# Attention on one core: the tensor engine's side work moved into the slots between the heads' scores, and the operands stacked in two pairs of heads

**Profile.** How to read it: one execution, slowest core, us unless ns; L and a number is a source line. 1 busy time by engine, 2 the same in 40 slices (tenths; PEclk the granted TensorE clock), 3 DMA queues, 4 the chain that set the end, 5 groups by cost and what they waited for, 6 DMA issues and landing times.

```text
span 3742.0 us, 79130 instructions
## 1 busy us (share of the span) xinstructions
PE 3087.6 (83%) x28105; PEld 2072.9 (55%) x28168; DVE 2885.2 (77%) x7872; ACT 1429.9 (38%) x2690; POOL 1330.4 (36%) x868
## 2 busy tenths in 40 slices
PE   6889888888888888888658888888888888888888
PEld 3334343343434334343247777777777777777777
DVE  3556656656665755666379999999999999999997
ACT  0444445444444544444323233233233333332332
POOL 0566646656565655656511111111111111111110
PEclk8999999999999999999879999999999999999999
DMA  2110111111011011011010000000000000000000
GB/s 55 36 36 22 34 35 31 25 37 35 19 38 36 21 35 36 24 31 36 20 36 3 2 2 3 2 2 2 3 2 2 3 2 2 2 3 2 2 3 4
DMA packets 60358, 67.84 MB, mean 18 GB/s; under 512 B 23090, under 2 KB 33231, under 8 KB 59999
## 3 DMA queue, kind: packets, MB, share of 16 engines
q1 hardware_dynamic: 60190, 65.56, 7.0%
HBM read 10.45 MB, written 4.19 MB: 4 GB/s over the span
## 4 chain that ended last, share of the span: by engine, by line
DVE 34%; issue 12%; PE 3%; DVEq 1%; ACT 0%; DMA 0%; SPq 0%; ACTq 0%
DVE ranks L1176 5%; DVE row_hot L1270 4%; DVE sided L1263 4%; DVE vals L1278 4%; DVE tops L1171 4%; DVE place L1189 2%; DVE block_hot L1251 2%; PE weight_ps L988 2%; DVE match L1194 1%; DVE best L1184 1%; DVE coded L1205 1%; DVE expert L1226 1%; DVE cand L1179 1%; DVE choice L1218 0%; PE up_ps L1000 0%
## 5 line engine op out<-in xcount | busy, mean ns | idle before, releaser
L663 DVE TENSOR_REDUCE maxima<-wide 128x1 f32<-128x768 f32 (+6 forms) x704 | 686.8, 1025 | 415.9 <-PE wide L389 413.9
L556 ACT ACTIVATE probs<-score 128x512 f32<-128x512 f32 (+3 forms) x1536 | 707.4, 490 | 697.0 <-PE score L416 370.0
L594 POOL TENSOR_TENSOR sums<-sums,probs 128x2048 f32<-128x2048 f32 (+3 forms) x256 | 776.1, 3032 | 118.1 <-ACT probs L556 94.7
L413 PE MATMUL score<-stack 98*128 98x512 f16 (+3 forms) x1536 | 506.8, 348 | 114.8 <-ACT probs L556 103.3
L988 PE MATMUL weight_ps<-sided,row_hot 128*128 128x64 f16 x8192 | 353.7, 203 | 288.1 <-DVE row_hot L1270 144.9
L1058 ACT ACTIVATE vals<-inner_ps 128x512 f32<-128x512 f32 x512 | 306.1, 598 | 669.4 <-PE inner_ps L975 669.4
L1102 POOL CAST ranksf<-ranks 128x128 f32<-128x128 uint32 x64 | 22.4, 350 | 1508.6 <-DVE ranks L1176 1508.6
L387 PE MATMUL wide<-stack 96*128 96x512 f16 (+3 forms) x1536 | 432.3, 357 | 127.1 <-DMA stack<-parts 96.9
L988 PEld LDWEIGHTS weight_ps<-sided,row_hot 128*128 128x128 f16 x8192 | 306.7, 104 | 370.1 <-DVE vals L1278 166.4
L975 PE MATMUL inner_ps<-xT,down 128*128 128x128 f32 x4096 | 479.5, 278 | 0.7 <-ACT vals L1058 0.7
L1000 PE MATMUL up_ps<-up,vals 128*128 128x128 f32 x4096 | 476.6, 278 | 0.0
(11 more groups left out here) (119 smaller groups left out, 3596.5 us busy)
## 6 DMA issues: line engine op xcount, KB each, us to landing
stack<-parts SPq DMA_DIRECT2D x768, 64.0 KB, 2.0
out_dram<-result SPq DMA_DIRECT2D x64, 64.0 KB, 1.5
down<-in_downT_dram SPq DMA_DIRECT2D x1, 2048.0 KB, 9.9
stack<-neg_parts SPq DMA_DIRECT2D x64, 8.0 KB, 1.8
x_next<-in_xT_dram SPq DMA_DIRECT2D x8, 116.0 KB
x_here<-in_xT_dram SPq DMA_DIRECT2D x8, 116.0 KB
peT<-in_peT_dram SPq DMA_DIRECT2D x1, 512.0 KB, 5.6
peb<-in_pe_dram SPq DMA_DIRECT2D x1, 512.0 KB, 6.7
```

Of the source, the lines that this page charges most:

```text
L413: mm = nc.tensor.matmul(e[:, 0:w], ks[0:EXACT + PARTS, h, P * kt:P * (kt + 1)], qs[0:EXACT + PARTS, h, q0:q0 + w], start=True, stop=not di ...
L556: nc.scalar.activation(probs[u % RING][:, h, 0:w], score[h % 2][:, 0:w], ACT.Exp)\
L594: nc.gpsimd.tensor_tensor(dst, dst, src, ALU.add).then_inc(pool_sums, 1)
L663: nc.vector.tensor_reduce(maxima[:, heads[0]:heads[0] + n, qt], src, AX_X, ALU.max)\
```

**Old kernel.**

| | before |
|---|---|
| median of 3 runs | 3752.89 us (3752.16 to 3757.0) |
| profiled execution, its own time | 3743.79 us |
| span of its profile | 3742.0 us |
| PE busy | 3087.6 us (83%) |
| DVE busy | 2885.2 us (77%) |
| ACT busy | 1429.9 us (38%) |
| POOL busy | 1330.4 us (36%) |

**Task.**

```python
# x (8, 32, 32, 29): 8 images of 1024 positions; D = 128, 16 heads of 32
h = x @ W_tok + positions
xh = einsum('bsi,hoi->bhso', h, Wl) + bl            # folded into Wq, Wk, Wv by the kernel
Q, K, V = xh @ Wq, xh @ Wk, xh @ Wv                 # per head, 32 columns each
A = softmax(where(causal, -inf, Q K^T))             # (8, 16, 1024, 1024)
h = layernorm(h + cat(A V) @ Wo.T + bo)
h = layernorm(h + ffn(h))                           # product keys, top 8 of 64 x 64 experts, 8 heads
```

**Modification.**

1. The mix of a unit stands behind head 1 of the next unit's scores, instead of behind head 3, and the last mix of a group behind head 1 of the next group's first unit.
2. The projections of q, k, v and the embedding are cut into halves and the output map into its eight tiles, and each part stands behind one head's scores. The q and k projections begin in unit 10 instead of at the end of unit 11, the first total moves from unit 10 to the last slot of unit 11, the second from unit 0 to unit 1.
3. The maxima stand behind heads 0, 2 and 3 from the last slot of unit 2 to that of unit 9, in place of units 4 to 10; in the group that has the output map, behind every head from unit 4 to unit 9. The transpose of the maxima stands behind head 0 of unit 10.
4. The 24 stacking DMAs are issued as 12 for heads 0 and 1 and then 12 for heads 2 and 3, with a semaphore for each pair; the pieces of maxima are reordered by pair, so that the first ten need the first pair only.
5. ScalarE and VectorE take their shares of this work at the matching slots. ScalarE copies v behind head 0 of unit 1 and rounds q behind head 0 and k behind head 3 of unit 11.

No matmul, activation, reduction or DMA is added or removed by the schedule; only their order on the engines differs.

```diff
--- before.py
+++ after.py
@@ -45,26 +45,36 @@
 
 UNITS = [(c, kt) for c in range(SEQ // CHUNK) for kt in range((c + 1) * CHUNK // P)]
 
-PIECES = [(qt, tuple(range(h, h + n))) for qt in range(QT)
-          for n in ((4, 4, 2, 2, 1, 1, 1, 1)[qt],) for h in range(0, HG, n)]
-
-PIECE_SLOTS = {4: 3, 5: 4, 6: 4, 7: 4, 8: 3, 9: 2, 10: 2}
-
-
-
-TOTAL1_AT = 0
-VALUES_AT = 1
-PROJECT_AT = 11
-ROWS_AT = 10
-TOTAL0_AT = 10
-OUT_AT = 1
-DEVIATE_AT = OUT_AT + 1
-SCALE_AT = OUT_AT + 2
-
-
-def pieces_at(u):
-    first = sum(n for v, n in PIECE_SLOTS.items() if v < u)
-    return PIECES[first:first + PIECE_SLOTS.get(u, 0)]
+PAIRS = 2
+PIECES = [piece for p in range(PAIRS)
+          for piece in [(qt, (2 * p, 2 * p + 1)) for qt in (2, 3)] + [(qt, (0, 1, 2, 3)) for qt in (0, 1) if p]
+          + [(qt, (h,)) for qt in range(4, QT) for h in (2 * p, 2 * p + 1)]]
+FIRST_OF_PAIR = (0, 10)
+
+
+MIX_SLOT = 1
+VALUES_AT = ((0, 2), (0, 3))
+VALUES_COPIED = (1, 0)
+TOTAL1_AT = (1, 2)
+OUT_GROUP = 0
+OUT_AT = ((1, 3), (2, 0), (2, 2), (2, 3), (3, 0), (3, 2), (3, 3), (4, 0))
+DEVIATE_AT = (6, 3)
+SCALE_AT = (7, 0)
+EMBED_GROUP = GROUPS - 2
+EMBED_AT = ((1, 3), (2, 0))
+ROWS_AT = (10, 0)
+Q_AT = ((10, 2), (10, 3))
+Q_ROUNDED = (11, 0)
+K_AT = ((11, 0), (11, 2))
+K_ROUNDED = (11, 3)
+TOTAL0_AT = (11, 3)
+PIECE_SLOTS = [(2, 3)] + [(u, h) for u in range(3, 10) for h in (0, 2, 3)]
+PIECE_SLOTS_OUT = [(4, 2), (4, 3)] + [(u, h) for u in range(5, 10) for h in range(HG)]
+
+
+def piece_at(g, at):
+    slots = PIECE_SLOTS_OUT if g == OUT_GROUP else PIECE_SLOTS
+    return PIECES[slots.index(at)] if at in slots else None
 
 
 def unit_span(c, kt):
...
@@ -261,16 +277,17 @@
             n, _gm, par = ahead_of(b, g, 2)
             if b is not None:
                 sp.wait_ge(score_full, 48 * (GROUPS * b + g + 1))
-            for part in range(PARTS):
+            for pair in range(PAIRS):
                 for i, plan in enumerate((Q_STACK, K_STACK)):
-                    if part == 0:
-                        sp.wait_ge(rounded, 2 * n + i + 1)
-                    else:
-                        wait_read(sp, *using(b, g, operand(b, g, i), last))
-                    for row in [r for r in range(len(plan)) if plan[r] == part]:
-                        for h in range(HG):
-                            sp.dma_start(stack[par][i][HD * row:HD * row + HD, h, :],
-                                         parts[i][HD * h:HD * h + HD, part, :]).then_inc(stacked[par], 16)
+                    for part in range(PARTS):
+                        if pair == 0 and part == 0:
+                            sp.wait_ge(rounded, 2 * n + i + 1)
+                        elif pair == 0:
+                            wait_read(sp, *using(b, g, operand(b, g, i), last))
+                        for row in [r for r in range(len(plan)) if plan[r] == part]:
+                            for h in (2 * pair, 2 * pair + 1):
+                                sp.dma_start(stack[par][i][HD * row:HD * row + HD, h, :],
+                                             parts[i][HD * h:HD * h + HD, part, :]).then_inc(stacked[par][pair], 16)
 
         def stack_rows(b, g, last):
 
...
@@ -338,43 +355,47 @@
...
         def max_scores(b, g, piece, last):
 
             qt, heads = piece
             buf, k = using(b, g, ("max",) + piece, last)
             _n, _gm, par = ahead_of(b, g, 1)
-            if piece == PIECES[0]:
-
-                pe.wait_ge(stacked[par], STACK_INC * (1 + same_parity_before(b, g, 1)))
+            for pair in range(PAIRS):
+                if piece == PIECES[FIRST_OF_PAIR[pair]]:
+                    pe.wait_ge(stacked[par][pair], STACK_INC * (1 + same_parity_before(b, g, 1)))
             wait_empty(pe, buf, k)
             qs, ks = stack[par]
             width = P * (qt + 1)
...
@@ -443,60 +464,66 @@
                                       start=True, stop=True)
             mm.then_inc(wide_full[buf], 1)
 
-        def out_map(b, g, last):
+        def out_map(b, g, tiles, last):
 
             buf, k = loop_use(b, g, "out", last)
             image = image_of(b, g)
-            wait_empty(pe, buf, k)
-            pe.wait_ge(x_here_loaded, 16 * (image + 1))
-            for t in range(QT):
+            if 0 in tiles:
+                wait_empty(pe, buf, k)
+                pe.wait_ge(x_here_loaded, 16 * (image + 1))
+            for t in tiles:
                 if P * t % CHUNK == 0:
                     pe.wait_ge(mixed_free[P * t // CHUNK], 1 + GROUPS * (image + 1))
                 cols = slice(P * t, P * (t + 1))
                 for gm in range(GROUPS):
                     nc.tensor.matmul(wide[buf][:, cols], catT[:, gm, cols], woT[:, gm, :], start=(gm == 0), stop=False)
                 mm = nc.tensor.matmul(wide[buf][:, cols], x_here[:, cols], wtok[:], start=False, stop=True)
-            mm.then_inc(wide_full[buf], 1)
-
-        embed(None, 0, False)
+            if QT - 1 in tiles:
+                mm.then_inc(wide_full[buf], 1)
+
+        embed(None, 0, range(2), False)
         for j in range(3):
-            project(None, 0, j, False)
+            project(None, 0, j, range(2), False)
         for piece in PIECES:
             max_scores(None, 0, piece, False)
         turn_maxima(None, 0, False)
         for j in range(2):
-            project(None, 1, j, False)
+            project(None, 1, j, range(2), False)
 
         def body(b, last):
             for g in range(GROUPS):
                 one, two = not (last and g >= GROUPS - 1), not (last and g >= GROUPS - 2)
+                begun = is_first(b) and g == 0
                 for u in range(len(UNITS)):
-                    todo = list(pieces_at(u)) if one else []
                     for h in range(HG):
+                        at = (u, h)
                         key_scores(b, g, u, h)
-                        if todo:
-                            max_scores(b, g, todo.pop(0), last)
-                    if u >= 1:
-                        mix(b, g, u - 1)
-                    if u == VALUES_AT and one:
-                        project(b, g, 2, last)
-                    if u == TOTAL1_AT and not (is_first(b) and g == 0):
-                        total(b, g - 1, 1, last)
-                    if u == OUT_AT and g == 0 and not is_first(b):
-                        out_map(b, -1, last)
-                    if u == PROJECT_AT and two:
-                        if g == GROUPS - 2:
-                            embed(b, g, last)
-                        project(b, g, 0, last)
-                        project(b, g, 1, last)
-                    if u == ROWS_AT and one:
-                        turn_maxima(b, g, last)
-                    if u == TOTAL0_AT:
-                        total(b, g, 0, last)
-                mix(b, g, len(UNITS) - 1)
+                        if h == MIX_SLOT and u >= 1:
+                            mix(b, g, u - 1)
+                        elif h == MIX_SLOT and not begun:
+                            mix(b, g - 1, len(UNITS) - 1)
+                        if piece_at(g, at) and one:
+                            max_scores(b, g, piece_at(g, at), last)
+                        if at in VALUES_AT and one:
+                            project(b, g, 2, [VALUES_AT.index(at)], last)
+                        if at == TOTAL1_AT and not begun:
+                            total(b, g - 1, 1, last)
+                        if at in OUT_AT and g == OUT_GROUP and not is_first(b):
+                            out_map(b, -1, [OUT_AT.index(at)], last)
+                        if at in EMBED_AT and g == EMBED_GROUP and two:
+                            embed(b, g, [EMBED_AT.index(at)], last)
+                        if at == ROWS_AT and one:
+                            turn_maxima(b, g, last)
+                        if at in Q_AT and two:
+                            project(b, g, 0, [Q_AT.index(at)], last)
+                        if at in K_AT and two:
+                            project(b, g, 1, [K_AT.index(at)], last)
+                        if at == TOTAL0_AT:
+                            total(b, g, 0, last)
             if last:
+                mix(b, GROUPS - 1, len(UNITS) - 1)
                 total(b, GROUPS - 1, 1, last)
-                out_map(b, GROUPS - 1, last)
+                out_map(b, GROUPS - 1, range(QT), last)
 
         looped(pe, body)
 
...
@@ -521,7 +548,9 @@
             n, gm, _par = ahead_of(b, g, 2)
             if b is not None or g == 1:
                 before = (g + 1) % 2
-                act.wait_ge(stacked[before], STACK_INC * (1 + (0 if b is None else same_parity_before(b, g, 1))))
+                for pair in range(PAIRS):
+                    act.wait_ge(stacked[before][pair],
+                                STACK_INC * (1 + (0 if b is None else same_parity_before(b, g, 1))))
             act.wait_ge(wide_full[buf], k + 1)
             bcol = bias[:, i * GROUPS + gm:i * GROUPS + gm + 1]
```

(143 more changed lines are left out.)

**Forecast.** The prediction took TensorE to set attention's pace, busy 210 of 250 us, with feed forward unchanged. Three terms and outside seams save 158 us, the transpose costs 15: 3753 - 158 + 15 = 3610 us, between 3520 and 3700.

**Outcome.** Faster: a run takes 2.6% less time than it did.

| | before | after |
|---|---|---|
| median of 4 runs | 3752.52 us | 3652.03 us (3647.88 to 3654.11) |
| ratio after/before | | 0.9735, 95% interval 0.9713 to 0.9756 |
| span of the profile | 3742.0 us | 3646.1 us |
| PE, DVE, ACT, POOL busy | 3087.6, 2885.2, 1429.9, 1330.4 us | 3044.6, 2887.6, 1452.8, 1336.3 us |

The kernel is 100 us faster. The end of attention shows where: the last multiplication that writes h1 (the result of attention) starts at 1861.2 us before and at 1768.5 us after, 93 us earlier; the rest of the span is 1881 us before and 1878 us after. So all but 3 of the profile's 96 us lie in attention.

What follows compares the result with a forecast made beforehand.

Steps and rivals of the forecast that it cites:

- The wait for the stack: Attention: earlier q and k projections and a first pair needing half the issue save 67 of TensorE's 76.8 us.
- the clock behind them: Score matmuls after the stack wait: without the gap the clock need not fall, 1.3 us a seam, 29 us saved.
- the seams outside its window: Attention seams beyond the profiled window: the same savings there add about 12 us.
- The scores' waits for exponentials: Attention scores: mixes and half projections now stand between them, saving half of 97.1 us, 50 us.
- The transpose: Transpose of the maxima, now one head after the last maximum: about 0.5 us more in each of 29, 15 us lost.
- The rival half: Group seams: early maxima and late normalisation lose 6 us at each of 32, ending about 3785 us; chance of slower 0.08.

**Why the prediction was right in its direction and range, and where it missed.**

The forecast was 3610 us, between 3520 and 3700, faster: 158 us from three terms, less 15 us for one cost. The kernel takes 3652.03 us, 100 us less than before.

**The main cause of the gain is the stacking by pairs of heads.** With that part alone, in the order of before, the kernel took 3608.45 us against 3750.53 us, 142 us less; with all of the change except that the first maxima wait for both pairs, it took 3806.69 us, 155 us more than the changed kernel. So the new order of the side work cost time: 44 us with the pairs (3652.03 against 3608.45), and 56 us with a first piece that waits for both (3806.69 against 3750.53), where the maxima, now a unit and more earlier, also wait longer for the stack (114.5 us against 76.8). The whole change is 142 us won and 44 us lost, give or take the few us by which the medians scatter.

**The wait for the stack: right, and more than the forecast.** The forecast took 67 us for the waits for the stack (it kept back a tenth of 76.8 us, which would leave 69), 29 us for the clock behind them, and a part of 12 us for the seams outside its window: at most 108 us. The wait vanished from the window as forecast, but the earlier projections, which the forecast named as a cause, weren't needed: with issue as late as before (24 DMAs from 966.63 us, in 15.79 us) the first pair had landed by the first piece at 980.33 us. The term measured 142 us. It was mis-sized in three places. Nothing of the wait was left in the window, so there was no tenth to keep back. The 22 waits of the window stand for 25 in the whole stage, 96.9 us, of which 6.8 us were left. And the clock was worth more: from one transpose of the maxima to the next, a group without other work takes some 50.8 us before and 45.5 with the pairs alone, 5.3 us less; 3.5 us of that are the wait, and about 1.8 us are the same matmuls done at the higher clock, where the forecast put 1.3 us a seam. The numbers it started from gave 1.7: a score of 0.63 us in place of 0.39 for 4.4 us. So 90 us of waits and, at 1.8 us in each of 25 seams, 45 us of clock come near the 142. The granted clock from 300 to 1700 us rose from 0.94 to 0.96 with the pairs alone. The Trainium skill (TensorE: Matmul & The Clock Gate, Part 1) describes a gate that passes either half or all of the clock's pulses by how busy the engine has been; the trace agrees, with a score matmul of 0.63 us right after the wait and 0.39 us four microseconds later.

**The scores' waits for exponentials: they went, and nothing was won.** The forecast kept half of 97.1 us as a gain, 50 us. The waits fell by 84 us, further than forecast, but the step from a shorter wait to a shorter time failed, since waits for VectorE took their place. The mix behind head 1 hides exponentials and at the same time bunches the maxima: three pieces in a row, some 0.7 us apart, against a VectorE that needs 1.07 us for each and two buffers. In the groups without the output map the waits for maxima rose from 16 to 31 us, and a new wait of 27.8 us stands at the first mix of a group, which now comes before VectorE has normalised the group before. With the mix back behind head 3 and all else changed, the kernel took 3576.47 us, 75 us less than the changed kernel; these waits for maxima fell to 2 us, the new one went, and the exponentials took back only 25 us. With the mix moved alone in the old order the kernel took 27 us more than before, but there the stack's wait grew by 20 us, so that run says less. The forecast saw VectorE at 153 of 250 us and took it for slack; an average says nothing of three pieces in a row.

**The transpose: right in kind, a third of its size.** It comes one head behind the last maximum. The forecast added 0.5 us a group, 15 us. The wait went from 21.3 to 45.9 us, and moving the transpose one slot later, behind the mix, took the wait to 16.3 us and the kernel to 3603.86 us, 48 us less than the changed kernel. That slot alone was worth as much as the whole loss of the new order.

**The rival half came true.** The forecast's way to a slower kernel said that maxima would begin before the first pair landed (from 200 us on they didn't) and that the normalisation would hold up a buffer or the next group's first mix: it did, by 27.8 us at the mix and 6.2 us at the buffer in front of the maxima.

**The rest of the new order gains.** With every part of the change but the mix's slot the kernel took 3576.47 us, 32 us less than with the pairs alone. The halved projections and embedding, the earlier maxima and the split output map weren't run one by one. Nor was the later transpose together with the mix behind head 3, so whether the 75 us and the 48 us add up is open.

**The group with the output map was overlooked.** The forecast has no term for it. It takes 67 to 71 us from transpose to transpose after, and 62 to 65 us with the pairs alone. Its pieces of maxima stand behind nearly every head and wait about 7 us a group for VectorE, 50 of the 81.0 us in all, where they waited 0.7 us before; with the mix back behind head 3, 44 us of this were still there. In the group read in detail two waits make up most of it: 3.49 us behind the layer norm's first operations on VectorE, and 2.75 us behind its last multiplication, which took 3.06 us where it took 1.23 before, because it now runs into GpSimd's sums (last section). Putting the output map's eight tiles closer together changed nothing that could be measured (3648.92 us, with waits of 2.84 and 2.89 us at the same two pieces). What this group would take without the two waits wasn't run.

**What to carry to other kernels.**

Split a transfer by what its first reader needs before you move work to cover it: here that alone gave more than the whole change. When an engine with side work is made to wait less for one neighbour, look at the spacing of what it hands to the next one: a consumer that is busy 61% of the time before (153 of 250 us) and 68% after still stalls its producer if three pieces come in a row and there are two buffers. Read such waits by group before naming their cause: here 50 of the 81.0 us for maxima stood in one group of four, and 44 of them were still there with the mix in its old slot. An instruction that waits for the last result of another engine wants one more piece of independent work in front of it, and a constant that moves it by one slot is the cheapest of all trials.

**What the runs showed of the hardware.**

VectorE's last multiplication of the layer norm, which writes h1 (h in the rows; two inputs of SBUF), took 3.06 us in the changed kernel, where it stands among GpSimd's sums, and 1.22 us in the kernel with the pairs alone, where a sum begins only in its last 0.2 us. From the timeline of the kernel after:

```profile
949.70 4.53 POOL L624 TENSOR_TENSOR sums<-sums,probs 128x2048 f32<-128x2048 f32 x1
...
952.25 3.06 DVE L744 TENSOR_TENSOR h<-y,rstd 128x1024 f32 x1 [0.23 <-DVE rstd L740]
954.66 5.01 POOL L624 TENSOR_TENSOR sums<-sums,probs 128x2048 f32<-128x2048 f32 x1 [0.43 <-ACT probs L585]
955.34 1.23 DVE L693 TENSOR_REDUCE maxima<-wide 128x2 f32<-128x1024 f32 x1
```

GpSimd's sum ends at 954.23 us, and the multiplication at 955.31, 1.1 us later, close to its own 1.22 us. That is so in all seven groups: it ends 1.08 us behind the end of a sum each time, whether it takes 3.06 or 3.44 us, and with the mix behind head 3, where it takes 2.32 to 2.37 us, as well (1.08 to 1.09 us). The next sum is held up in turn: it takes 5.01 us in place of 4.53 and ends 4.36 us behind the multiplication. The Trainium skill (SBUF — State Buffer, Who interferes with whom and the summary of rules) says that such a VectorE instruction contends with a GpSimd one that reads SBUF, and that the one issued second is blocked until the first finishes; the trace agrees with it. The piece of maxima behind it reads PSUM and took 1.23 us with GpSimd at work. The multiplication's wait costs about 2 us of VectorE in each of seven groups (1.83 us in this one), in front of a TensorE wait of 2.75 us; its share of the time wasn't measured.
